# A graph layer on one core: 13 places for nodes in a counted chunk in place of 14, and builds spread among the dense matmuls

**Profile.** One profiled execution on the slowest core, in us unless ns is written; L12 is line 12 of the kernel. 1 busy time (PEld: TensorE's weight loads), 2 busy tenths in 40 slices (PEclk: granted clock), 3 DMA queues, 4 the chain that ended last, 5 costly groups with the idle time before them and its releaser, 6 DMA issues.

```text
span 1505.2 us, 28522 instructions
## 1 busy us (share of the span) xinstructions
PE 1422.6 (95%) x8366; PEld 819.4 (54%) x8366; DVE 939.9 (62%) x2005; ACT 902.3 (60%) x1857; POOL 1071.8 (71%) x1132
## 2 busy tenths in 40 slices
PE   6776699999999999999999999999999999999997
PEld 4664255555555555555555555555555555555554
DVE  8998656565655656565556656565555656565553
ACT  4567666656655666656666566656666665656660
POOL 5970677777776777777777677677677777767765
PEclk8879899999999999999999999999999999999999
DMA  9137433333333333333333333333333333333332
GB/s 219 49 119 192 140 88 90 92 94 94 93 95 83 93 93 85 90 89 91 90 93 92 83 97 90 84 88 99 80 91 88 92 91 93 94 80 99 88 86 73
DMA packets 117452, 145.21 MB, mean 96 GB/s; under 512 B 21276, under 2 KB 100140, under 8 KB 117102
## 3 DMA queue, kind: packets, MB, share of 16 engines
q0 software_dynamic: 48192, 99.79, 26.4%
q1 hardware_dynamic: 69104, 43.57, 10.6%
HBM read 120.72 MB, written 22.56 MB: 95 GB/s over the span
## 4 chain that ended last, share of the span: by engine, by line
PE 73%; ACT 10%; DVE 7%; ACTq 4%; issue 4%; POOL 2%; DMA 1%; POOLq 0%; DVEq 0%; SPq 0%
PE bank L1446 38%; PE bank L1437 19%; PE bank L1426 11%; ACT XE L864 9%; PE bank L1457 5%; ACTq L859 3%; DVE HB L953 2%; POOL XE L700 2%; DVE HB L942 1%; DVE XE L1004 1%; DMA table<-HB 1%; DVE HB L1009 1%; PE bank L1309 1%; ACTq L864 1%; DVE XE L998 1%
## 5 line engine op out<-in xcount | busy, mean ns | idle before, releaser
L700 POOL DMA_INDIRECT XE<-table,srci x1004 | 989.5, 986 | 401.1 <-issue 277.1
L864 ACT CAST XE<-bank 128x462 f32 x1677 | 810.2, 582 | 515.3 <-PE bank L1437 513.6
L1446 PE MATMUL bank<-HB,XE 128*128 128x387 bf16 x4214 | 819.1, 327 | 1.2 <-ACT XE L864 1.2
L1446 PEld LDWEIGHTS bank<-HB,XE 128*128 128x128 bf16 x4214 | 409.0, 97 | 288.1 <-ACT XE L864 1.7
L1437 PE MATMUL bank<-XE 128*128 128x462 bf16 x1677 | 469.0, 360 | 26.6 <-DVE XE L1181 8.7
L1181 DVE TENSOR_SCALAR XE<-XE,rel 128x1372 bf16<-128x1372 f16 x559 | 328.4, 600 | 225.1 <-PE bank L1437 225.0
L1437 PEld LDWEIGHTS bank<-XE 128*128 128x128 bf16 x1677 | 161.9, 97 | 246.2 <-ACT XE L864 117.2
L1426 PE MATMUL bank<-XE 128*128 128x387 bf16 x1004 | 208.3, 327 | 2.7 <-DMA XE<-table,srci 1.5
L1195 DVE COPY XE<-bank 128x129 f32<-128x129 f32 x131 | 38.0, 290 | 261.7 <-PE bank L1426 261.7
L1166 DVE TENSOR_TENSOR XE<-bank,rel 128x1408 bf16<-128x1408 f32 (+1 forms) x88 | 146.8, 1668 | 0.0
L1426 PEld LDWEIGHTS bank<-XE 128*128 128x128 bf16 x1004 | 97.2, 97 | 72.2 <-DMA XE<-table,srci 3.0
(11 more groups left out here) (158 smaller groups left out, 451.4 us busy)
## 6 DMA issues: line engine op xcount, KB each, us to landing
XE<-table,srci POOLq DMA_INDIRECT x1004
x_st<-in_x SPq DMA_DIRECT2D x97, 64.0 KB
XE<-own_rows SPq DMA_DIRECT2D x97, 64.0 KB
out_nodes<-XE SPq DMA_DIRECT2D x97, 64.0 KB
table<-HB SPq DMA_DIRECT2D x4, 1358.0 KB, 10.9
XE<-in_x SPq DMA_DIRECT2D x6, 896.0 KB, 11.0
own_rows<-XE SPq DMA_DIRECT2D x5, 896.0 KB, 3.8
table<-HB SPq DMA_DIRECT2D x6, 388.0 KB, 9.0
```

The lines of the kernel that those rows point to most:

```text
L700: pool.indirect_dma_start(G[:, n % SLOTS, :], None, table3[:, :], bass.IndirectOffsetOnAxis(ap=srci[:, c0 + j:c0 + j + 1], axis=0)).then_i ...
L864: A_.copy(A[s % 2][:, h0:h1, bass.ds(column, W14)], BUILD[i][:, 0:(h1 - h0) * W14].rearrange("p (h w) -> p h w", w=W14)).then_inc(counts_m ...
L1446: last = T.matmul(DENSE[s % 2][:, 0:3 * (D + 1)], A[s % 2][:, h, 0:P], H3[:, h, 0:3 * (D + 1)], start=(h == 0), stop=(h == HI - 1), skip_g ...
```

**Timings so far.**

- median of 3 runs: 1506.67 us (1505.39 to 1507.52)
- profiled execution, its own time: 1506.94 us
- its span: 1505.2 us
- TensorE matmul busy: 1422.6 us (95%)
- TensorE weight load busy: 819.4 us (54%)
- VectorE busy: 939.9 us (62%)
- ScalarE busy: 902.3 us (60%)
- GpSimd busy: 1071.8 us (71%)
- granted TensorE clock, mean: 0.977

**Computes.**

```python
def reference(x, src, dst, W, b):          # x 12500 x 128, 200000 edges sorted by dst
    h = relu(layernorm(x))
    deg = segment_sum(ones, dst)
    norm = maximum(deg, 1) ** -0.5
    msg = concat([h[dst], h[src]]) @ W.T + b
    msg = (norm[src] * norm[dst])[:, None] * msg
    return x + segment_sum(msg, dst)
```

**Modification.** The width of a counted chunk (`W14`) goes from 14 to 13 columns, so a build matmul goes from 33 x 14 = 462 columns to 33 x 13 = 429 (the last of three from 448 to 416), and the pair matrix from 98 x 14 to 98 x 13 elements. In the blocks a build q of the next block stands ahead of dense matmul 1 + 36q/5, so seven or eight dense matmuls lie between two builds, where before it stood behind a whole group of four or five, by a fixed list of slots. Ahead of the first block the slots stay as they were.

```diff
-    W14 = 14
+    W14 = 13
...
+    BUILD_AHEAD = [1 + 36 * q // 5 for q in range(GP)]
+
     def build_slots(r):
 
-        return {13: (0, 0, 1, 2, 3, 4, 5, 6, 7, 8, 9, 10, 11), 7: (0, 1, 3, 4, 6, 7, 9), 6: (0, 1, 3, 4, 6, 8), 0: ()}[len(BUILDS[r])]
+        s, i = place_of_turn(r)
+        if s is None:
+            return [max(0, n - 1) for n in range(len(BUILDS[r]))]
+        return [next(j for j in range(GS[i]) if BUILD_AHEAD[q] < dense_part(r, j)[1]) for _, q in BUILDS[r]]
...
                         h0, h1 = dense_part(r, j)
-                        if h1 > h0:
-                            dense(s, h0, h1)
+                        for h in range(h0, h1):
+                            for n, (_, q) in enumerate(BUILDS[r]):
+                                if BUILD_AHEAD[q] == h:
+                                    build(B0[r] + n)
+                            dense(s, h, h + 1)
...
                         for n in range(len(BUILDS[r])):
-                            if slots[n] == j:
+                            if s is None and slots[n] == j:
                                 build(B0[r] + n)
```

**Estimate beforehand.** TensorE alone would save 23 plus 59, 82 us, down to about 1,425 us, but GpSimd's gathers set a floor of about 1,436 us; with 6 to 8 us of remaining waits the forecast was 1,443 us, range 1,431 to 1,468.

**Outcome.** The edit saved 1.8% of the run time.

The changed kernel takes 1480.59 us (median; 1478.79 to 1481.23) against 1507.09 us of the kernel before in the same comparison: ratio 0.9824, interval 0.9807 to 0.9841, so 26.5 us faster. The forecast was 1,443 us with a range from 1,431 to 1,468: the side is right, the time lies above the range. The profiled execution spans 1479.4 us. The mean granted TensorE clock is 0.978 against 0.977, so the clock has no part in it.

What follows compares the result with a forecast made beforehand.

Steps and rivals of the forecast that it cites:

- GpSimd's floor: GpSimd's gathers in the blocks: 1,506.7 us less 70.5 us waited for TensorE leaves about 1,436 us as the least time.
- 33 columns fewer are worth 23 us on TensorE: Build matmuls on TensorE: 33 columns fewer in each of about 1,677, at about 0.42 ns a column, save 23 us.
- The even distances take 59 us of stalls away: Builds after only four dense matmuls wait for ScalarE to empty three banks: 179 builds of 0.33 us, 59 us, would go.
- TensorE alone would go down to about 1,425 us: TensorE in the blocks: narrower builds and removed stalls would give back 82 us, if GpSimd allowed all of it.
- the 82: TensorE's whole predicted saving in us: 23 from narrower build matmuls and 59 from builds no longer waiting for ScalarE.
- 6 to 8 us on top of it for waits of either side: TensorE and GpSimd, both near 29 us a block with gathers released four at a time: remaining waits add 6 to 8 us.
- the row of 70.5 us: Profile row of GpSimd's idle put down to TensorE, 70.5 us in all, which the prediction subtracted from 1,506.7 us.
- while gathers cost what they do: Condition on GpSimd's floor of about 1,436 us: nothing of the change shortens a gather; 1,004 gathers stay 989.5 us busy.
- VectorE's pair operation may lose its rate at rows of 13: VectorE's pair at twice 600 ns: 559 add 335 us, kernel near 1,520 us; slower by over 0.2% had chance 0.05.

**Why the prediction missed: GpSimd's floor was set too low.**

The main cause of the measured time: the two parts of the change together relieve TensorE by more than GpSimd could follow. GpSimd's 1,004 gathers now run one after another without a single idle time longer than 0.32 us, from 157 us to 1,468 us of a span of 1,479 us. Only what GpSimd had spent in real waits before could be gained, less what its gathers grew by. The rows for GpSimd's idle between gathers sum to 347.6 us before (277.1 put down to issue, 70.5 to TensorE) and to 305.7 us after (257.2 and 48.5), 41.9 us less; its gathers grew from 989.5 to 1,005.4 us, 15.9 us more. That is 26.0 us, and 26.5 us were measured. TensorE's side gives the same: from start to start the builds of three matmuls made among the dense matmuls take 382 us before and 298 us after, 84 us less, but 44 us more stand ahead of one-hot matmuls that wait for a gather to land, and 13 us more ahead of the small matmuls that place sums and wait for VectorE. That leaves 27 us.

Point by point:

- *33 columns fewer are worth 23 us on TensorE.* A build of three matmuls that does not stall went from 0.584 to 0.544 us, 22 us over the 546 builds made among dense matmuls. The term holds. With the width alone changed the kernel took 1480.6 us, 26.9 us less than before, while most of the builds' waits stayed (105 us of 117); but GpSimd has no long wait left in that run either, so its time alone does not price this term.
- *The even distances take 59 us of stalls away.* The waits of the builds for ScalarE fell from 358 to 76 and from 117.2 to 19.7 us. From start to start the builds before had 63 us above 0.584 us each, 168 of them with 0.96 us on average; after the change none takes more than 0.65 us. The term holds too. With even distances alone the kernel took 1475.5 us.
- *TensorE alone would go down to about 1,425 us.* With the change and 81 gathers left out, where TensorE has no wait for a gather among its rows, the kernel took 1435.5 us: 72 us of the 82. The builds gave the 84 us; the sum left out a wait for VectorE that the new order brings ahead of the matmuls that place sums, with 12 us from start to start in that run and next to nothing before.
- *GpSimd's floor is 1,506.7 less 70.5, about 1,436 us, and 6 to 8 us on top of it for waits of either side.* This step failed, in two terms. First, the row of 70.5 us was taken for waiting time. Its 108 waits hold the gap of 0.30 us that every gather has, whatever it is put down to; after the change the same row still has 159 waits and 48.5 us, the longest of them 0.3 us. What could be taken away was 42 us, some 38 of it in that row and 4 in the row of issue gaps. Second, "while gathers cost what they do" did not hold: the mean gather rose from 986 to 1,001 ns. The floor was so 1,507 less 42 plus 16, 1,481 us, and the kernel sits on it.
- *VectorE's pair operation may lose its rate at rows of 13.* It did not: 589 ns on average at 98 rows of 13 against 600 ns at 98 rows of 14. But this operation mattered in a way that the prediction did not have. In the timeline of the changed kernel 640 gathers overlap a pair (one such operation) and last 1.03 us on average; the others last 0.95 to 0.96 us on average, whether VectorE does something else or nothing. Before the change 627 gathers overlapped one, at 1.00 us. With the pair cut to 2 of its 98 rows the mean gather fell to 955 ns and the kernel to 1434.6 us, 46 us less, all of it in the gathers. The Trainium skill, "SBUF — State Buffer", section "SBUF: two separate sides", says that VectorE in a two-port mode holds a port pair that GpSimd needs to write its descriptors, so that a DMA issued from GpSimd seems to be blocked by VectorE. The trace agrees that a gather can stand until VectorE is done, and gives the size here; that the pair runs in such a mode, or that this port is where the two meet, no run here shows. Only 36% of the overlapping gathers are over 0.97 us, and where the pair falls decides. For 167 gathers of the changed kernel the pair began 0.10 to 0.42 us ahead of the gather, and every one of these ended 0.82 to 0.83 us after its pair's end, however much they overlapped. They hold 37.6 of the 48.6 us by which all gathers exceed 0.953 us each. Before the change 119 gathers lay so, with 20.2 of 32.7 us: that is where the gathers grew.

The two parts are therefore no sum: the width alone gave 26.9 us, the even distances alone 32.0 us, both together 26.5 us. The third is even a little worse than the second, because its gathers are 5.6 us longer in all (1,005.4 against 999.8). With the even distances alone 115 gathers started 0.10 to 0.42 us into a pair, with both parts 167. Why one order puts more of them there than another was not settled.

**What to carry to other kernels.**

Before a saving on the busiest engine is summed up, take the next engine's floor from start to start of its steady work: here (0.95 + 0.30) us a gather and its lengthened cases, not its busy time plus the waits that the profile names. If an engine's gap is the same under every label, it is a cost of its own and no slack; subtract that gap from each wait before calling the rest recoverable. And once a second engine is the bound, look at what lengthens its instructions: here 46 us lay in an operation of a third engine, more than in either part of the change.

**What the runs showed of the hardware.**

- An indirect gather of 128 rows takes GpSimd 0.95 us when it overlaps no pair operation, and 0.30 us pass before the next. The Trainium skill, "Perfetto Trace Analysis", section "GPSIMD Engine Instruction", advises to time this engine by the spacing of starts; the trace agrees, since the 0.95 us are only three quarters of the 1.26 us from start to start.
- Rows of 13 two-byte elements run no slower on VectorE than rows of 14, and no faster to speak of (for 98 rows 589 and 600 ns on average, medians 579 and 577). The Trainium skill, "Vector Engine (DVE) Microarchitecture Reference", section 5.1, "Performance modes", states that with one source a pair of elements does not span two rows, so that a row of odd length ends in a tick with one element: 7 ticks a row either way, an estimate from that page with which the trace agrees.
